# Attention scores on the upper and lower half of the TensorE rows, with the causal mask as products of its own

**Profile.** How to read it: one execution, slowest core, us unless ns; L and a number is a source line. 1 busy time by engine, 2 the same in 40 slices (tenths; PEclk the granted TensorE clock), 3 DMA queues, 4 the chain that set the end, 5 groups by cost and what they waited for, 6 DMA issues and landing times.

```text
span 558.6 us, 8043 instructions
## 1 busy us (share of the span) xinstructions
PE 518.6 (93%) x2712; PEld 233.6 (42%) x2712; DVE 461.6 (83%) x659; ACT 334.8 (60%) x492; POOL 314.4 (56%) x338
## 2 busy tenths in 40 slices
PE   2999889999999999999999998999979999999985
PEld 1533223323333333333333333555556666656643
DVE  6398587999999999999999997887877868868731
ACT  2438995757766737665576711541347776767773
POOL 2000047899899997999799896369632212212110
PEclk9999659999999999999999999999999999999999
DMA  8311864444435548254532215639523314233000
GB/s 250 146 50 50 293 257 131 134 141 137 156 115 179 197 146 264 68 163 139 183 119 94 69 44 114 156 111 202 204 92 68 89 47 106 73 82 78 17 23 20
DMA packets 46975, 69.94 MB, mean 125 GB/s; under 512 B 5579, under 2 KB 23987, under 8 KB 46355
## 3 DMA queue, kind: packets, MB, share of 16 engines
q1 hardware_dynamic: 46774, 69.33, 40.8%
q0 software_dynamic: 160, 0.10, 0.1%
HBM read 57.09 MB, written 11.93 MB: 124 GB/s over the span
## 4 chain that ended last, share of the span: by engine, by line
PE 55%; DVE 20%; issue 12%; ACT 8%; POOL 3%; DMA 1%; SPq 0%; DVEq 0%; POOLq 0%; ACTq 0%
PE bank L594 7%; PE bank L605 7%; PE bank L1235 6%; PE bank L618 6%; PE bank L1218 6%; PE bank L1175 5%; DVE bank L826 4%; PE bank L582 3%; DVE rowmax L1533 3%; PE bank L633 3%; DVE h L836 3%; PE bank L1150 2%; POOL hC L877 2%; ACT probs L1400 1%; POOL ffn_rows L883 1%
## 5 line engine op out<-in xcount | busy, mean ns | idle before, releaser
L877 POOL TENSOR_TENSOR hC<-h,c_rep 128x1024 f32<-128x1024 f32 x64 | 150.9, 2358 | 81.7 <-DVE h L836 79.8
L836 DVE TENSOR_TENSOR_SCAN h<-dA,bank 128x1024 f32<-128x1024 f32 x64 | 146.3, 2286 | 2.0
L1533 DVE TENSOR_REDUCE rowmax<-bank 128x1 f32<-128x384 f32 (+3 forms) x176 | 104.5, 637 | 27.5 <-PE bank L1175 27.0
L735 ACT ACTIVATE dA<-delta_rep,A 128x512 f32<-128x512 f32 (+1 forms) x128 | 81.7, 710 | 22.6 <-DVE h L836 22.4
L883 POOL TENSOR_TENSOR ffn_rows<-ffn_rows,w_rep 128x512 f32<-128x512 f32 x64 | 81.1, 1268 | 9.5 <-DVE ffn_rows L811 5.6
L1400 ACT ACTIVATE probs<-bank 128x896 f32<-128x896 f32 x64 | 59.0, 922 | 36.4 <-PE bank L1218 35.3
L745 ACT ACTIVATE silu_g<-bank 128x512 f32<-128x512 f32 x68 | 38.9, 596 | 66.9 <-PE bank L594 66.7
L826 DVE TENSOR_TENSOR bank<-du_rep,bank 128x1024 f32<-128x1024 f32 x64 | 78.1, 1221 | 0.2
L605 PE MATMUL bank<-xnP,gate_v 128*128 128x512 f32 x128 | 68.9, 621 | 4.6 <-DVE last_du L330 2.3
L594 PE MATMUL bank<-xnP,gate_g 128*128 128x512 f32 x128 | 71.3, 643 | 1.5 <-ACT silu_g L745 1.5
L618 PE MATMUL bank<-ffn_rows,down 128*128 128x512 f32 x128 | 68.9, 620 | 0.0
(11 more groups left out here) (172 smaller groups left out, 737.2 us busy)
## 6 DMA issues: line engine op xcount, KB each, us to landing
w_rep<-comb_dram SPq DMA_DIRECT2D x64, 256.0 KB, 3.2
delta_rep<-delta_dram SPq DMA_DIRECT2D x32, 256.0 KB, 4.0
du_rep<-du_dram SPq DMA_DIRECT2D x32, 256.0 KB, 3.8
c_rep<-c_dram SPq DMA_DIRECT2D x16, 256.0 KB, 3.4
q_rows<-q_stack SPq DMA_DIRECT2D x32, 96.0 KB
k_rows<-k_stack SPq DMA_DIRECT2D x32, 96.0 KB
q_free<-q_stack SPq DMA_DIRECT2D x32, 96.0 KB
q_stack<-qk_parts SPq DMA_DIRECT2D x4, 384.0 KB, 3.4
```

What stands on the lines that cost most here:

```text
L735: ins = nc.scalar.activation(dA[:, n % A_SLOTS, g, g:], delta_rep[:, r % REP_SLOTS, g, g:], ACT.Exp, scale=scale)
L836: nc.vector.tensor_tensor_scan(row(h[:, n % 2]), row(dA[:, n % A_SLOTS]), row(bank[:, DBU:DBU + 2, :]), 0.0, ALU.mult, ALU.add).then_inc(s ...
L877: nc.gpsimd.tensor_tensor(hC[:, n % C_SLOTS], h[:, n % 2], c_rep[:, q, :].unsqueeze(1).to_broadcast([P, 2, SEQ]), ALU.mult).then_inc(hC_do ...
L1533: nc.vector.reduce_max(rowmax[:, t % 2, i, heads[0]:heads[-1] + 1], src, AX_X).then_inc(max_done, 1)
```

**Old kernel.**

| | us | share of the span |
|---|---|---|
| profiled execution, its time | 560.41 | |
| its span | 558.6 | |
| PE (TensorE) busy | 518.6 | 93% |
| DVE (VectorE) busy | 461.6 | 83% |
| ACT (ScalarE) busy | 334.8 | 60% |
| POOL (GpSimd) busy | 314.4 | 56% |

**Task.**

```python
q, k, v = (split(q), split(k), split(v))          # B, 16, T, 8
q = apply_rope(q, sin, cos)
k = apply_rope(k, sin, cos)
scores = jnp.einsum('bhqd,bhkd->bhqk', q, k) / jnp.sqrt(jnp.float32(dh))
causal = jnp.triu(jnp.ones((T, T), dtype=bool), k=1)
scores = jnp.where(causal[None, None], jnp.float32(-1000000000.0), scores)
attn = jax.nn.softmax(scores, axis=-1)
out = jnp.einsum('bhqk,bhkd->bhqd', attn, v)
out = out.transpose(0, 2, 1, 3).reshape(B, T, D)
return out @ wo
```

**Modification.** Heads are put on the two halves of the array's rows: even heads on rows 0 to 50, odd heads on rows 64 to 114, each with 48 rows of data and 3 of the maximum. The mask becomes a product of its own over 64 rows, accumulated into the diagonal blocks of the same bank. `q_free` is dropped, and with it its loads; the stacks are loaded by halves. The products of a head's scores alternate in program order with those of a maximum chunk of a head on the other half. A step now has 12 chunks, in another order.

```diff
@@ -42,8 +42,8 @@
 HEADS, DH = 16, 8
 GROUPS, GH = 4, 4
 COMBOS = 6
-QK0 = 64
-QK1 = QK0 + COMBOS * DH
+MASK = 64
+QK1 = COMBOS * DH
 QK2 = QK1 + PARTS
 HIDDEN, HID_CHUNKS = 384, 3
 HALF, ROPE_STEPS = P // 2, 3
...
@@ -893,12 +893,13 @@
 
 def load_stack(sp, T, t):
     b, g = t // GROUPS, t % GROUPS
-    for rows, name in ((T["q_rows"], "q_stack"), (T["k_rows"], "k_stack"), (T["q_free"], "q_stack")):
+    for rows, name in ((T["q_rows"], "q_stack"), (T["k_rows"], "k_stack")):
         for e in range(2):
             src = T[name][b, e].rearrange("h r c t -> h (r c) t")
-            src = src[GH * g:GH * (g + 1)].rearrange("h r t -> r h t")
-            lo = QK0 + e * COMBOS * DH // 2
-            sp.dma_start(rows[lo:lo + COMBOS * DH // 2, g, :, :], src).then_inc(T["stack_in"][g], 16)
+            src = src[GH * g:GH * (g + 1)].rearrange("(n a) r t -> a r n t", a=2)
+            for a in range(2):
+                lo = MASK * a + e * COMBOS * DH // 2
+                sp.dma_start(rows[lo:lo + COMBOS * DH // 2, g, :, :], src[a]).then_inc(T["stack_in"][g], 16)
 
 
 def layer1(nc, D, T, out, ctx):
...
@@ -947,7 +948,8 @@
     att_turned, attT_ready, o_ready, result_ready, result_out = (sem(n) for n in (
         "att_turned", "attT_ready", "o_ready", "result_ready", "result_out"))
 
-    chunks = ([(0, (0, 1, 2, 3)), (1, (0, 1)), (1, (2, 3))] + [(i, (hl,)) for i in (2, 3) for hl in range(GH)])
+    chunks = ((3, 1, (0,)), (2, 1, (0,)), (1, 1, (0, 1)), (3, 0, (0,)), (2, 0, (0,)), (1, 0, (0, 1)),
+              (3, 1, (1,)), (2, 1, (1,)), (0, 1, (0, 1)), (3, 0, (1,)), (2, 0, (1,)), (0, 0, (0, 1)))
     NCH = len(chunks)
     EARLY = 2 * NCH
     out_dram = out.rearrange("b (n p) c -> b p n c", p=P)
...
@@ -984,8 +986,9 @@
 
         def place_max(t):
             sp.wait_ge(neg_t_ready, t + 1)
-            for rows in (q_rows, q_free):
-                sp.dma_start(rows[QK1:QK2, t % G, :, :], neg_t[:, t % 2, :]).then_inc(m_in[t % 2], 16)
+            for a in range(2):
+                dst = q_rows[MASK * a + QK1:MASK * a + QK2, t % G, :, :]
+                sp.dma_start(dst, neg_t[2 * PARTS * a:2 * PARTS * (a + 1), t % 2, :]).then_inc(m_in[t % 2], 16)
 
         def store(b):
             sp.wait_ge(result_ready, b + 1)
...
@@ -993,13 +996,14 @@
 
         sp.wait_ge(T["g_ready"], BATCH * (PERIODS + 1))
         sp.wait_ge(T["v_ready"], BATCH * (PERIODS + 1))
-        sp.dma_start(q_rows[0:QK0].rearrange("p g h t -> p (g h t)"), D["q_mask"]).then_inc(rows_in, 16)
+        for a in range(2):
+            dst = k_rows[MASK * a + QK1:MASK * a + QK2].rearrange("p g h t -> p (g h t)")
+            sp.dma_start(dst, D["ones"]).then_inc(rows_in, 16)
         sp.wait_ge(T["B_ready"], BATCH * PERIODS // 2)
+        sp.dma_start(q_mask[:], D["q_mask"]).then_inc(rows_in, 16)
+        sp.dma_start(k_mask[:], D["k_mask"]).then_inc(rows_in, 16)
         sp.wait_ge(T["hC_done"], BATCH * PERIODS)
-        sp.dma_start(k_rows[0:QK0].rearrange("p g h t -> p (g h t)"), D["k_mask"]).then_inc(rows_in, 16)
-        sp.dma_start(k_rows[QK1:QK2].rearrange("p g h t -> p (g h t)"), D["ones"]).then_inc(rows_in, 16)
         sp.wait_ge(T["hidden_done"], BATCH * (PERIODS + 1))
-        sp.dma_start(q_free[0:QK0].rearrange("p g h t -> p (g h t)"), D["no_mask"]).then_inc(rows_in, 16)
         store_parts(0)
         sp.wait_ge(parts_out[0], 16 * N_STORES)
         for t in range(G):
...
@@ -1151,12 +1155,11 @@
                                           w_ffn[:, 2, m * P:(m + 1) * P], start=(m == 0), stop=(m == C - 1))
             mm.then_inc(down_ready, 1)
 
-        def max_chunk(t, n):
+        def max_begin(t, n):
             if t >= NT:
                 return
             if n == 0:
-                pe.wait_ge(stack_in[t % G], 96 * (t // G + 1))
-            i, heads = chunks[n]
+                pe.wait_ge(stack_in[t % G], 128 * (t // G + 1))
             done = t * NCH + n
             if done == 0:
                 pe.wait_ge(x1_ready, BATCH)
...
@@ -1167,15 +1170,31 @@
             before = s1_before(done)
             if before is not None:
                 pe.wait_ge(max_done, before + 1)
-            width, k = (i + 1) * P, len(heads)
-            dst = bank[:, s1_bank(done), 0:k * width]
-            for s, hl in enumerate(heads):
-                for rows, lo, hi in ((q_free, 0, i * P), (q_rows, i * P, width)):
-                    if lo < hi:
-                        mm = nc.tensor.matmul(dst[:, s * width + lo:s * width + hi],
-                                              rows[0:QK1, t % G, hl, i * P:(i + 1) * P],
-                                              k_rows[0:QK1, t % G, hl, lo:hi], start=True, stop=True)
-            mm.then_inc(s1_ready, 1)
+
+        def max_data(t, n, k):
+            i, a, heads = chunks[n]
+            if t >= NT or k >= len(heads):
+                return
+            width, rows = (i + 1) * P, slice(MASK * a, MASK * a + QK1)
+            nc.tensor.matmul(bank[:, s1_bank(t * NCH + n), k * width:(k + 1) * width],
+                             q_rows[rows, t % G, heads[k], i * P:(i + 1) * P], k_rows[rows, t % G, heads[k], 0:width],
+                             start=(k == 0), stop=False)
+
+        def max_mask(t, n):
+            if t >= NT:
+                return
+            i, a, heads = chunks[n]
+            width, rows = (i + 1) * P, slice(MASK * a, MASK * a + MASK)
+            dst = bank[:, s1_bank(t * NCH + n), 0:len(heads) * width].rearrange("p (h k) -> p h k", k=width)
+            nc.tensor.matmul(dst[:, :, i * P:width], q_mask[rows, :],
+                             k_mask[rows, :].unsqueeze(1).to_broadcast([MASK, len(heads), P]), start=False, stop=True
+                             ).then_inc(s1_ready, 1)
+
+        def max_chunk(t, n):
+            max_begin(t, n)
+            max_data(t, n, 0)
+            max_data(t, n, 1)
+            max_mask(t, n)
 
         def early(b, k):
             for n in early_chunks(b, k):
...
@@ -1211,14 +1230,48 @@
                 pe.wait_ge(rope_done, 2 * ROPE_STEPS * BATCH)
             else:
                 pe.wait_ge(hid_done, NX)
-            for j in (2 * half, 2 * half + 1):
-                at = 2 * P if j == 3 else 0
-                for rows, lo, hi in ((q_rows, j * P, (j + 1) * P), (q_free, (j + 1) * P, SEQ)):
-                    if lo < hi:
-                        mm = nc.tensor.matmul(bank[:, S2 + min(j, 2), at + lo - j * P:at + hi - j * P],
-                                              k_rows[0:QK2, t % G, hl, j * P:(j + 1) * P],
-                                              rows[0:QK2, t % G, hl, lo:hi], start=True, stop=True)
-            mm.then_inc((s2a_ready, s2b_ready)[half], 1)
+
+        def score_data(t, hl, j):
+            if t >= NT:
+                return
+            rows, at = slice(MASK * (hl % 2), MASK * (hl % 2) + QK2), 2 * P if j == 3 else 0
+            nc.tensor.matmul(bank[:, S2 + min(j, 2), at:at + SEQ - j * P],
+                             k_rows[rows, t % G, hl // 2, j * P:(j + 1) * P], q_rows[rows, t % G, hl // 2, j * P:SEQ],
+                             start=(j < 3), stop=False)
+
+        def score_mask(t, hl, j):
+            if t >= NT:
+                return
+            rows = slice(MASK * (hl % 2), MASK * (hl % 2) + MASK)
+            n = 2 if j == 2 else 1
+            dst = bank[:, S2 + j, 0:2 * P * n].rearrange("p (n k) -> p n k", n=n)[:, :, 0:P]
+            mm = nc.tensor.matmul(dst, k_mask[rows, :], q_mask[rows, :].unsqueeze(1).to_broadcast([MASK, n, P]),
+                                  start=False, stop=True)
+            if j >= 1:
+                mm.then_inc((s2a_ready, s2b_ready)[j - 1], 1)
+
+        def first_half(t, hl, n):
+            score_begin(t, hl, 0)
+            score_data(t, hl, 0)
+            max_begin(t + 2, n)
+            max_data(t + 2, n, 0)
+            score_data(t, hl, 1)
+            max_begin(t + 2, n + 1)
+            max_data(t + 2, n + 1, 0)
+            score_mask(t, hl, 0)
+            max_mask(t + 2, n)
+            score_mask(t, hl, 1)
+            max_mask(t + 2, n + 1)
+
+        def second_half(t, hl, n):
+            score_begin(t, hl, 1)
+            score_data(t, hl, 2)
+            max_begin(t + 2, n)
+            max_data(t + 2, n, 0)
+            score_data(t, hl, 3)
+            max_data(t + 2, n, 1)
+            score_mask(t, hl, 2)
+            max_mask(t + 2, n)
 
         def values(t, tiles):
             if not 0 <= t < NT:
...
@@ -1327,34 +1380,23 @@
         pe.wait_ge(wo_in, 16)
         for s in range(NT + 2):
             done = batch_of(s - 2)
-            max_chunk(s + 2, 0)
-            scores(s, 0, 0)
-            max_chunk(s + 2, 1)
-            scores(s, 0, 1)
+            first_half(s, 0, 0)
+            second_half(s, 0, 2)
             values(s - 1, (0,))
-            max_chunk(s + 2, 2)
-            scores(s, 1, 0)
+            first_half(s, 1, 3)
             if done is not None:
                 turn_att(done)
```

(49 more changed lines are left out.)

**Forecast.** TensorE was taken to set the pace of the attention steps; 0.85 us less over 14 steps saves 12 us, mask products in the last two steps add 1 us: 550 us predicted, range 541 to 563.

**After the run.** Change in run time: +0.77%.

The changed kernel takes 565.54 us (median of 6 runs, 564.17 to 567.01) against 560.85 us for the kernel before (6 runs, the three known ahead and three more, 559.68 to 562.55): a ratio of 1.0077, 95% interval 1.0053 to 1.0101, so 4.7 us slower. The span of the profiled execution grew from 558.6 to 564.8 us.

What follows compares the result with a forecast made beforehand.

Steps and rivals of the forecast that it cites:

- the 12 us expected over the first 14 steps: Attention steps: a step falls from 8.32 to about 7.5 us, 0.85 us less over 14 steps, 12 us in all.
- the two halves of the rows run at once: TensorE in attention steps: products on different row halves overlap, so a step streams about 7,400 column times, not 10,240.
- no overlap as its rival: Attention steps: mask's 4,096 columns add 1.7 us to each of some 14; kernel near 585 us; slower overall 0.16.
- I take 0.85 us a step: Attention steps: of 1.2 us less TensorE streaming, 0.85 us arrives, giving a step of about 7.5 us.
- the 1.2 us that it found in overlapping products: TensorE in an attention step: column streaming falls from 4.3 to 3.1 us if products on both halves overlap.
- VectorE by its total (79% busy): VectorE in attention steps: 6.5 us of work a step, plus one more reduction, keeps part of the 1.2 us from arriving.
- ScalarE's exponential at the end of a step: End of an attention step: the 0.92 us exponential must end before the next head's first half; little work fills the gap.
- counted steps with both kinds of scores: Attention steps: 5,120 columns for each kind of scores, 10,240 in all, 4.3 us a step; the saving taken over 14 steps.
- added 1 us for the two last steps: Last two steps: without partner products, mask products add some 0.1 us a head, 1 us in all.

**Why the prediction was wrong.**

In sum, the kernel got slower because the gain forecast for the attention steps did not come and two places around them lost time. In the profiled executions the 12 us expected over the first 14 steps came to 1.0 us (2.3 without the clock's fall in step 1), and 4.1 us lost in the early chunks of maxima and 4.1 us in the last two steps, 3.2 of them at half clock, outweighed it.

**Right: the two halves of the rows run at once.** The prediction rested on it, with no overlap as its rival. In the changed kernel's trace a score product and a maximum product on the other half, of 512 columns each, start in the same hundredth of a microsecond (475.60 us), and the next pair follows after 0.22 us, about the time that one such product takes alone (0.23 us). TensorE's part of a step's critical chain fell from 7.0 us to about 4.0, in part because some of its products now run beside the other engines' parts.

**Wrong, and the main cause of the missing gain: "I take 0.85 us a step".** Of the 1.2 us that it found in overlapping products it expected 0.85 us a step; a plain step gained 0.04 us (8.32 to 8.28). TensorE set the old step, and the prediction took VectorE by its total (79% busy) and of the waits named one alone, for ScalarE's exponential at the end of a step. But TensorE works in program order, and its products wait for results of VectorE and ScalarE at fixed places. With less of its own work between these places, the waits closed into a ring: ScalarE's copy and exponentials (1.8 us), TensorE's first half of the scores (0.75 us), VectorE's two reductions, a normalisation and a third reduction (2.25 us), TensorE's rest (3.3 us). The ring is 8.28 us long, the old step was 8.32. With only the normalisation moved behind the third reduction, no work changed, a plain step took 7.78 us and the ratio to the kernel before went from 1.0077 to 1.0016. So the order of the waits, not an engine's total, had held the step. That took back most of the 4.7 us, but still did not give the forecast gain: the steps then gained 5.9 us in the trace of the shortest of the ten executions. Moving ScalarE's copy behind the exponential as well, and the products that turn the copied values behind the next step's first scores, made a step 8.07 us, as a ring through a DMA of 1.87 us that carries the maxima then ended last. The Trainium skill, "TensorEngine Tiling (Array Packing)", PSUM Bottleneck, warns that tiling speeds up TensorE but not the emptying of the accumulators; the trace agrees in kind, since the chain's 2.25 us on VectorE read them.

**Missed: the early chunks.** The prediction counted steps with both kinds of scores and left out the maxima of the first two steps, which are made earlier in 24 chunks, between feed-forward products. In the changed kernel they run without a partner on the other half, so the change adds to them and saves little. From the first of them to the first exponential the kernel took 34.08 us, as against 30.00: +4.1 us, the largest steady loss. Waits for VectorE are not the reason: those that the timeline shows there sum to 3.80 us, as against 4.06 before. Making the mask products there twice added 0.94 us in one run, while the waits shrank by 0.81 us, so one set takes some 1.75 us of TensorE's time. The rest is not isolated by a run; what the traces show is that a change of shape costs more. A whole-array product starts 0.14 us after the start of a 128-column mask product (380.78 to 380.92 us), where before it followed a 128-column product after 0.05 us (381.76 to 381.81). And the first half-row product starts 0.95 us after the second of two whole-array groups (379.37 to 380.32), where before the chunk's first product did so after 0.86 us (380.51 to 381.37). With some 24 changes, one way or the other, that is about 2.2 us, an estimate from these stamps; with the mask products it would make up most of the 4.1. The Trainium skill, "TensorEngine Tiling (Array Packing)", Key Properties, states that a change of tiling mode drains TensorE; the gap agrees. Grouping the chunks otherwise took 1.65 us off the stretch, only in part by shorter waits (3.44 us in place of 3.80): two pairs of chunks on different halves then stood side by side and ran at once, 1,024 columns in 0.23 us.

**Mis-sized: the tail.** The prediction added 1 us for the two last steps, whose scores have no partner. At full clock the size came out: with only the normalisation moved, step 14 and what follows it took 1.0 us more than before (7.51 and 17.34, against 6.94 and 16.88), though no run isolates the mask products there. In the changed kernel's trace they took 4.1 us more, because the granted clock fell to half from about 537 to 544 us.

**Missed: the clock.** The prediction has no term for it. Before, it stayed at 1.00 through the attention, up to 556 us of 558.6. In six of the seven profiles with the halves it fell at least once there while TensorE had work, at 412 to 432, 500 to 508 or 535 to 564 us. The mean clock of a run was 0.968 to 0.971 in all six runs of the changed kernel, and 0.972 to 0.981 in 18 runs of the kernel before. In the changed kernel's trace the falls cost some 4.4 us: step 14 took 10.67 us against 7.51 at full clock, step 1 took 9.54 against 8.27 of a plain step. What decides the place is not settled. With the maxima's products made again in the last two steps, on the other half, the clock stayed up in step 14, but it did so in two runs without them too. Waits do not settle it either: with only the normalisation moved, TensorE waited as long for VectorE at the same places (0.88 and 0.90 us, as against 0.87 and 0.91 in the changed kernel), and in that trace the clock stayed at 1.00. With the normalisation moved, those products repeated and the early chunks regrouped all at once, it fell at the start of attention and in the last step instead, and 562.68 us came out where 557 to 559 were expected.

**What to carry to other kernels.**

Before taking time out of the engine that sets a step, follow one turn of the waits that cross engines: the next bound is the longest ring among them, not the next busiest engine, and the busy shares (VectorE 79%, ScalarE 71% here) did not show it. Where a ring is the bound, moving a small operation to behind the one that somebody waits for can be worth more than the work saved (0.46 us moved, 0.5 us a step won). The halves of the array paid here only where two products on different halves stood side by side in program order, within a step and between the early chunks: count the places where a product stays alone or the shape changes, and look at the granted clock there.

**What was not expected of the hardware.**

Half-row products ran at the column rate of whole-row ones, with 51 or 48 of 64 rows in use: 512 columns in 0.22 us from start to start (475.60 to 475.82 us in the changed kernel), two such products side by side. A change between half-row and whole-array products cost some 0.09 us more than none, in either direction. The granted clock fell from 1.00 to 0.50 (2.4 to 1.2 GHz) in stretches of attention where TensorE had run half-row products with waits between them; in the kernel before, whole-row products with waits in the same stretches kept it at 1.00, and so did half-row products in one trace of seven. Where it falls changes from one variant to the next. With the early chunks regrouped the times scattered more, 562.64 to 568.81 us against 558.88 to 562.63 for the kernel before beside them; those of the changed kernel itself did not (2.8 us from lowest to highest, as against 2.9).
